# Four chained layers on eight cores: attentions, residuals, state read-out and dummy matmuls rewritten together

## The chip, the cores and the metric

The kernel runs on all 8 cores of one Trainium2 chip. Times are device microseconds (us) of the slowest core. Each core works alone on its own batches; nothing is exchanged. The engines are PE (TensorE matmul; PEld its weight load), DVE (VectorE), ACT (ScalarE), POOL (GpSimd) and SP (SyncE, which issues most DMAs).

## The reference

Four layers, the output of each being the input x of the next, on 32 batches of 64 rows x 256 channels, all in float32; ctx is a second input of the same shape:

```
layer 0: k,v = concat(ctx, x) @ kv_w + b;  q = x @ q_w + b            # 16 heads of 16, 128 keys
         a = softmax(mask(q k^T / 16)) v @ out_w + out_b + x
         x = gelu(rmsnorm(a)*w @ w1 + b1) @ w2 + b2 + x
layer 1: xa = ln(x); sx = shift(xa) - xa; t = tanh((xa + sx*maa_x) @ maa_w1)
         five mixes xa + sx*(maa + t_f @ maa_w2)  ->  w, k, v, r, g
         w = exp(-exp(decay + tanh(xw @ d1) @ d2)); S_t+1 = w S_t + k v^T   # 32 heads of 8, state 8x8
         y = r (u k v^T + S_t);  x += (groupnorm(y)*gn_w + gn_b) * silu(g) @ Wo
         x += sigmoid(xr2 @ fWr) * (relu(xk2 @ fWk)^2 @ fWv)
layer 2: x += attn(ln1(x), mask) @ w_ao + b;  x += attn(ln2(x), ctx) @ w_co + b
         x += gelu(ln3(x) @ w1 + b1) @ w2 + b2      # scores*mask - 10000*(1-mask), then softmax
layer 3: x + tanh(gate) * softmax(where(mask, Q K^T/4, -inf)) V @ Wo,  K,V from ln(ctx)
```

## The kernel before

Each core has 4 batches, as two **lanes** of 2 batches (128 rows). Both lanes run the whole program. Each engine's instruction stream is an interleaving of the two lanes' generators, written out by hand: the string `ORDER[engine]` names at each step the lane whose next piece is emitted. Inside an engine everything then runs in that order; between engines there are only semaphores. Each lane has four PSUM banks, taken in turn: `full` semaphores say that PE has written one, `free` semaphores that it has been drained.

All weights are loaded once (14.5 MB in the first 45 us). `BUSY` names stages before which PE runs bf16 matmuls of ones into a free bank, whose results nobody reads (`pe_busy`, L345): 80 in all, 10 of them ahead of the first data.

An attention runs so: K or Q is written twice, each copy with every second head zeroed ("eo"), so that a 32-row slice of it holds one head; scores go to four banks (L422/L428 in layer 0, each bank's mask first; L437/L441 elsewhere); DVE takes maxima (L915, L855), ACT or DVE subtract and ACT exponentiates (L1209, L1145, L1158); DVE sums (L789) and inverts (L791); POOL (L1327) or DVE (L796) multiply the 128x512 probabilities by the inverse; PE transposes them (L352), ACT copies them out (L1118), PE multiplies by V (L477), then by the output weights (L384); DVE adds the residual (L758). In the self and cross attention DVE multiplies the scores by the mask (L833), and the additive part is added by DVE for the first half (L845) and by POOL for the second (L1336).

In layer 1 the state runs as 4 units per lane of 128 partitions x 512: PE spreads v into a bank (L600/L602), DVE multiplies k in (L967) and scans in two halves (L970), POOL multiplies by r (L1391; the last unit DVE, L977). PE sums over the state (L652), DVE adds the bonus (L990), PE centres (L658), ACT squares and copies (L1260/61), PE makes variances (L665), DVE takes the inverse root by three Newton steps (L995 to L1004), PE spreads it back (L672), DVE forms yT (L1013/1016). The projections are L364, L377 and L393, the MLPs L497 and L506, the low-rank products L574/576, L590, L616 and L627.

## Time and profile before

| | us |
|---|---|
| median of 3 runs (223.59 to 227.68) | 227.25 |
| the profiled execution: span of its slowest core, core 0 | 225.2 |
| span of its fastest core, core 3 | 211.6 |
| PE busy, 1556 matmuls | 194.2 (86%) |
| DVE busy, 293 | 122.4 (54%) |
| ACT busy, 262 | 90.7 (40%) |
| POOL busy, 86 | 57.5 (26%) |

The profiled execution's own time is the 225.2 us from its first to its last instruction; it lies between the lowest and the highest run, 2.05 us under the median. Busy time is the time in which an instruction of the engine ran; a busy PE need not be fast, since the chip grants TensorE either 2.4 GHz (1.00 in the profile) or 1.2 GHz (0.50), and the same matmul takes about twice as long at the lower. The stages on core 0, both lanes together, are: layer 0 to 66.6 us, layer 1's time mix to 122, its channel mix to 133, self attention to 160.7, cross attention to 186.3, MLP to 201.7, layer 3 to the end.

### The profile page before, as it was taken

What the parts mean: (1) busy time and instruction counts of PE and PEld (TensorE: products, weight loads), DVE (VectorE), ACT (ScalarE), POOL (GpSimd) and SP (SyncE); (2) the same over time, 40 slices, a digit from 0 to 9 for tenths busy, and PEclk for the clock granted to TensorE, in tenths of its full rate; (3) what the DMA queues carried; (4) which work ended last, traced back from release to release, by engine and by line L of the source; (5) the groups of instructions that cost most, each with busy time, mean ns of one, the idle gap of its engine ahead of it and who ended that gap; (6) DMA issues with size and microseconds to landing.
All of it is one profiled execution on the core that took longest, in us unless ns stands there. A gap on an engine that the chain in (4) does not pass through costs nothing.

```text
span 225.2 us, 4180 instructions; the slowest of 8 cores (211.6 to 225.2 us)
## 1 busy us (share of the span) xinstructions
PE 194.2 (86%) x1556; PEld 145.9 (65%) x1556; DVE 122.4 (54%) x293; ACT 90.7 (40%) x262; POOL 57.5 (26%) x86
## 2 busy tenths in 40 slices
PE   6599999779997999995878799669758689999993
PEld 2587778569884878873337397536545459986662
DVE  0257582531355117799767656996487763007460
ACT  0063702966331523301011235873366846254342
POOL 1044060540403341973000123222232232001010
PEclk9679655899999555999796999985999969997859
DMA  6999999910000000000000000000000000000001
GB/s 104 314 300 279 336 389 366 342 55 3 0 0 0 4 0 0 3 0 0 1 0 0 3 0 4 0 1 3 0 3 0 3 0 0 3 0 1 3 0 47
DMA packets 5059, 14.46 MB, mean 64 GB/s; under 512 B 1744, under 2 KB 3504, under 8 KB 4400
## 3 DMA queue, kind: packets, MB, share of 16 engines
q1 hardware_dynamic: 4304, 13.13, 17.6%
q10 hardware_dynamic: 736, 1.08, 2.2%
q8 instruction: 12, 0.20, 0.3%
q14 instruction: 7, 0.06, 0.1%
HBM read 13.95 MB, written 0.26 MB: 63 GB/s over the span
## 4 chain that ended last, share of the span: by engine, by line
PE 58%; DVE 18%; ACT 9%; DVEq 5%; issue 4%; DMA 3%; POOL 1%; ACTq 0%
PE l_banks L497 7%; PE l_banks L384 7%; PE l_banks L506 6%; PE l_banks L428 6%; PE l_banks L352 6%; PE l_banks L364 6%; PE l_banks L377 4%; DMA w_a<-in_w_a 3%; DVE l_work L845 3%; PE l_banks L441 3%; ACT l_work L1118 2%; PE l_banks L345 2%; ACT l_work L1209 2%; PE l_banks L477 2%; ACT l_work L1145 2%
## 5 line engine op out<-in xcount | busy, mean ns | idle before, releaser
L1327 POOL TENSOR_TENSOR l_work<-l_work,l_small 128x512 f32<-128x512 f32 x12 | 12.5, 1042 | 55.2 <-DVE l_small L791 55.2
L345 PE MATMUL l_banks<-ones_bf 128*128 128x512 bf16 x80 | 24.8, 428 | 1.3 <-POOLq L1424 1.2
L1118 ACT COPY l_work<-l_banks 128x512 f32<-128x512 f32 x20 | 11.7, 609 | 21.9 <-PE l_banks L352 21.8
L352 PE MATMUL l_banks<-ident,l_work 128*128 128x128 f32 x80 | 16.0, 360 | 2.9 <-POOL l_work L1327 2.7
L1315 POOL TENSOR_TENSOR l_small<-l_small,scalars 128x1 f32<-128x1 f32 x10 | 5.5, 552 | 47.2 <-DVE l_small L748 47.2
L789 DVE TENSOR_REDUCE l_small<-l_work 128x8 f32<-128x512 f32 (+1 forms) x20 | 13.5, 676 | 6.5 <-ACT l_work L1209 4.0
L352 PEld LDWEIGHTS l_banks<-ident,l_work 128*128 128x128 f32 x80 | 12.7, 187 | 6.4 <-POOL l_work L1327 4.3
L345 PEld LDWEIGHTS l_banks<-ones_bf 128*128 128x128 bf16 x80 | 8.0, 107 | 10.2 <-issue 4.3
L428 PE MATMUL l_banks<-l_first,l_eo_l 32*128 32x128 f32 x64 | 13.8, 378 | 0.0
L1185 ACT ACTIVATE l_work<-l_banks,vecs 128x128 f32<-128x128 f32 x32 | 9.1, 368 | 11.4 <-PE l_banks L497 11.4
L428 PEld LDWEIGHTS l_banks<-l_first,l_eo_l 32*128 32x128 f32 x64 | 11.8, 271 | 2.9 <-issue 2.9
L364 PE MATMUL l_banks<-l_work,w_b 128*128 128x128 f32 x64 | 11.6, 347 | 0.0
L377 PE MATMUL l_banks<-l_inT,w_a 128*128 128x128 f32 (+1 forms) x32 | 8.4, 448 | 3.2 <-DMA w_a<-in_w_a 3.2
L364 PEld LDWEIGHTS l_banks<-l_work,w_b 128*128 128x128 f32 x64 | 10.5, 251 | 1.1 <-issue 0.8
L1209 ACT ACTIVATE l_work<-l_banks,l_small 128x128 f32<-128x128 f32 x32 | 9.2, 404 | 3.1 <-DVE l_small L915 3.1
L970 DVE TENSOR_TENSOR_SCAN l_work<-l_first,l_banks 128x256 f32<-128x256 f32 x16 | 10.1, 674 | 0.6
L1382 POOL TENSOR_TENSOR l_work<-l_work,l_xaS 128x256 f32<-128x256 f32 x10 | 6.7, 679 | 14.6 <-DVE l_work L955 14.0
L377 PEld LDWEIGHTS l_banks<-l_inT,w_a 128*128 128x128 f32 x32 | 7.2, 282 | 4.6 <-DMA w_a<-in_w_a 3.7
L967 DVE TENSOR_TENSOR l_banks<-l_banks,l_bk 128x512 f32<-128x512 f32 x8 | 5.6, 696 | 7.1 <-PE l_banks L602 6.6
L758 DVE TENSOR_TENSOR l_x<-l_banks,l_x 128x256 f32<-128x256 f32 x10 | 4.2, 421 | 9.2 <-PE l_banks L506 5.1
L855 DVE TENSOR_REDUCE l_small<-l_banks 128x8 f32<-128x512 f32 x4 | 2.8, 691 | 11.4 <-PE l_banks L441 11.4
L915 DVE TENSOR_REDUCE l_small<-l_banks 128x4 f32<-128x512 f32 x8 | 5.5, 690 | 5.7 <-PE l_banks L428 5.7
(207 smaller groups left out, 421.3 us busy)
## 6 DMA issues: line engine op xcount, KB each, us to landing
w_d<-in_w_d SPq DMA_DIRECT2D x1, 3072.0 KB, 24.2
w_am<-in_w_am SPq DMA_DIRECT2D x1, 2048.0 KB, 15.0
w_c<-in_w_c SPq DMA_DIRECT2D x1, 1792.0 KB, 13.8
w_b<-in_w_b SPq DMA_DIRECT2D x1, 1632.0 KB, 12.3
w_kv<-in_w_kv SPq DMA_DIRECT2D x1, 1024.0 KB, 16.1
rows<-in_rows SPq DMA_DIRECT2D x1, 640.0 KB, 9.4
consts<-in_consts SPq DMA_DIRECT2D x1, 514.0 KB, 9.2
l_inT<-in_inT SPq DMA_DIRECT2D x2, 256.0 KB, 7.4
```

The costliest lines, as they stand in the source:

```text
L345: pe.matmul(L.bk.all[:, i * BANK:(i + 1) * BANK].rearrange("p (n k) -> p n k", k=P), ones_bf[:, :], ones_bf[:, :].unsqueeze(1).to_broadcas ...
L352: ins = pe.transpose(t[:, i * P:(i + 1) * P], src, ident[:, :])
L364: ins = pe.matmul(o, w[:, ct, m * P:(m + 1) * P], r, start=(ct == 0), stop=(ct == CT - 1))
L377: ins = pe.matmul(o, w[:, ct, m * P:(m + 1) * P], r, start=(ct == 0), stop=(ct == CT - 1))
L384: ins = pe.matmul(t[:, 0:C], x(k), w[:, k, :], start=(k == 0), stop=(k == CT - 1))
L428: ins = pe.matmul(t[j][:, at:at + KX], L.eo[tag][q, m, b, :, :].rearrange("p r t -> p (r t)"), L.k0[q, m, b * KX:(b + 1) * KX], start=Fals ...
L497: ins = pe.matmul(t[:, i * T:(i + 1) * T], w1[:, ct, m * P:(m + 1) * P], L.xnT[:, ct, :], start=(ct == 0), stop=(ct == CT - 1))
L506: ins = pe.matmul(t[:, 0:C], L.hidden[:, k, :], w2[:, k, :], start=(k == 0), stop=(k == FT - 1))
L789: v.tensor_reduce(den, p, AX_X, ALU.add)
L1118: s.copy(out, src).then_inc(L.bk.free_sem(key), 1)
L1209: ins = s.activation(L.probs[u][:, i * KX:(i + 1) * KX], t[:, i * KX:(i + 1) * KX], ACT.Exp, bias=L.nmax[:, u, i:i + 1])
L1327: p.tensor_tensor(q, q, L.den[:, u, 0:n].unsqueeze(2).to_broadcast([P, n, BANK // n]), ALU.mult).then_inc(L.sig["normal"].sem, 1)
```

## The change

- **Attentions.** The inverse is no longer multiplied into the probabilities. They are transposed right after the exponential; DVE writes the 16 inverses of a row out to 128x256, PE transposes that (2 more transposes), ACT copies it out, and DVE multiplies by it when it drains the heads. In layer 0 the keys are now the spread operand, q is the stationary one, all masks come first, and the four 32-row slices of PE alternate. Layer 3's masks come first too. The additive mask is added on POOL alone.
- **Residuals and biases as products.** x goes into the output bank by a product with the identity, biases by a row of ones, v's bias through the output weights. BN_STATS reads the bank, ACT copies x out of it. The load of bias rows falls from 640 KB to 5 KB.
- **Time mix.** The lora and decay products start from xa itself with prescaled weights (made by POOL); the state is summed and centred in one chain of 8 full matmuls per lane, unit by unit, where before came L652, L990 and L658. The scan covers both halves at once; the last unit's product with k is on POOL, its bank copied by ACT. The bonus enters through the centring product, gn_b through two extra products. The inverse root takes 10 DVE operations, not 12.
- **Drains** on DVE, ACT and POOL become waits on a semaphore that the engine itself raises.
- **Dummies**: 14 instead of 80. ScalarE's tables are loaded by small activations ahead of need. `ORDER` is new for all engines, cross attention's k and v move into the time mix, the MLPs go in 4 pieces.

Instructions, before and after: PE 892 and 895 matmul instructions (without the dummies 812 and 881), DVE 295 and 274, ACT 268 and 288, POOL 90 and 85.

```diff
 BUSY = (
     {
-        "l0 q": 10, "l0 probsT 1": 1, "l0 hidden": 1, "ln1 normT": 2, "lora": 1, "var_y": 1, "rstd_rows": 9, "wo": 2,
-        "fk": 9, "self normT": 1, "self rows": 1, "cross scores": 6, "l3 q": 4, "l3 scores": 2, "proj maa_g": 3,
+        "l0 probsT 0": 1, "l3 heads": 1, "l3 rows": 4,
     },
     {
-        "l0 hidden": 1, "spread": 1, "var_y": 1, "rstd_rows": 5, "wo": 3, "self probsT 0": 6, "self rows": 1,
-        "cross scores": 2, "cross rows": 6, "l3 rows": 1,
+        "self normT": 2, "cross q": 2, "xT": 3, "l3 probsT 1": 1,
     },
 )
...
-            t = [pe_open(pe, L, tag, "scores", j, bank=j) for j in range(PT_)]
-            if first:
-                for j in range(PT_):
-                    pe.matmul(t[j].rearrange("p (m k) -> p m k", m=CT), share_bf[:, :],
-                              L.mask0.rearrange("p b k -> p (b k)").unsqueeze(1).to_broadcast([P, CT, G * KX]), start=True, stop=False)
-                    q = slice(32 * j, 32 * j + 32)
-                    for m in range(CT):
-                        for b in range(G):
-                            at = (m * G + b) * KX
-                            ins = pe.matmul(t[j][:, at:at + KX], L.eo[tag][q, m, b, :, :].rearrange("p r t -> p (r t)"),
-                                            L.k0[q, m, b * KX:(b + 1) * KX], start=False, stop=(m, b) == (CT - 1, G - 1))
-                    ins.then_inc(L.bk.full_sem((tag, "scores", j)), 1)
...
+                for m in range(CT):
+                    for j in units:
+                        q, t = slice(32 * j, 32 * j + 32), L.bk.tile((tag, "scores", j))
+                        for b in range(G):
+                            ins = pe.matmul(t[b * S:(b + 1) * S, m * 2 * KX:(m + 1) * 2 * KX], L.q[q, m, b * S:(b + 1) * S],
+                                            L.eo[tag][q, m, b, :, :].rearrange("p r t -> p (r t)"), start=False, stop=m == CT - 1)
...
+            if tag != "l3":
+                pe.matmul(t[:, 0:C], ident[:, :], L.x[:, :], start=True, stop=False)
...
+            pe.wait_ge(sig["inv"].sem, sig["inv"].at(ATT[tag] + 1))
+            t = pe_open(pe, L, tag, "inv", bank=3 if first else 0)
+            for c in range(2):
+                ins = pe.transpose(t[:, c * T:(c + 1) * T], L.xn[:, c * P:(c + 1) * P], ident[:, :])
...
-            t = pe_open(pe, L, "y")
-            for e in range(2):
-                for i in range(4):
-                    ins = pe.matmul(t[32 * i:32 * i + 32, 0:CT * T], state_sum[:, e, :], L.state[:, i, e, :], start=(e == 0), stop=(e == 1))
...
+            t = pe_open(pe, L, "yc", takers=2)
+            pe_taken(pe, L, "bonus")
+            pe.matmul(t[:, 0:CT * T], centre, flat(L.bonus), start=True, stop=False)
+            yield
+            pe.wait_ge(sums_ready.sem, sums_ready.at())
+            for i in range(4):
+                pe_busy(pe, L, f"y {i}", bank=(L.bk.turn + 1) % 4)
+                pe.wait_ge(sig["read"].sem, sig["read"].at(i + 1))
+                for e in range(2):
+                    ins = pe.matmul(t[:, 0:CT * T], sums_less_mean[:, 2 * i + e, :], L.state[:, i, e * MB * S:(e + 1) * MB * S],
+                                    start=False, stop=(i, e) == (3, 1))
...
+        def v_inverse(v, L, tag):
+            v.wait_ge(L.own_v.sem, L.own_v.n)
+            v.reciprocal(L.den, L.den).then_inc(L.own_v.sem, L.own_v.up())
+            v.wait_ge(L.own_v.sem, L.own_v.n)
+            v.tensor_copy(L.xn.rearrange("p (n d) -> p n d", d=D), L.den.unsqueeze(2).to_broadcast([P, NH, D])).then_inc(L.sig["inv"].sem, 1)
+        def v_heads(v, L, tag):
+            v.wait_ge(L.bk.taken_sem((tag, "inv")), L.bk.taken_at((tag, "inv")))
+            v.wait_ge(L.bk.full_sem((tag, "heads")), L.bk.full_at((tag, "heads")))
+            h = L.bk.tile((tag, "heads"))
+            v.tensor_tensor(L.headsT[:, 0, :], h[:, 0:T], L.inv_T[:, 0, :], ALU.mult).then_inc(L.sig["scaled"].sem, 1)
...
-                kv = bk.tile(key).rearrange("p (e n t) -> p e n t", e=2, t=S)
-                v.tensor_tensor(kv, kv, L.bk_[:, :, 0:S].unsqueeze(1).to_broadcast([P, 2, MB, S]), ALU.mult)
-                v.drain()
-                for e in range(2):
-                    ins = v.tensor_tensor_scan(L.state[:, i, e, :], flat(L.wS), bk.tile(key)[:, e * MB * S:(e + 1) * MB * S], 0.0,
-                                               ALU.mult, ALU.add)
...
+            def scan(i):
+                v.tensor_tensor_scan(L.state[:, i], flat(L.wS), L.state[:, i], 0.0, ALU.mult, ALU.add).then_inc(sig["scanned"].sem, 1)
...
-            p.tensor_tensor(q, q, c, ALU.add).then_inc(L.sig["added"].sem, 1)
+            for u in range(2):
+                p.wait_ge(L.bk.taken_sem((tag, "scores", 2 * u)), L.bk.taken_at((tag, "scores", 2 * u)))
+                q = L.probs[u].rearrange("p (n k) -> p n k", k=S)
+                p.tensor_tensor(q, q, c, ALU.add).then_inc(L.sig["added"].sem, 1)
+                yield
...
+                    p.tensor_scalar(W["maa_w1_own"][:, ct, :], W["maa_w1"][:, ct, :], rest[:, ct:ct + 1], None, ALU.mult).then_inc(own_p.sem, own_p.up())
...
-            sp.dma_start(rows[:, :], a["rows"].partition_broadcast(P)).then_inc(load["rows"].sem, 16)
...
+            sp.dma_start(bias_rows[0:1, :], a["rows"]).then_inc(load["rows"].sem, 16)
```

**First place: PE, layer 0's scores.** Before (L377 are q and k, L555 v, L422 the mask, L428 a bank's scores, 4 instructions of 128x128 a bank and lane; the first number pair is the output's shape, x the count):

```order
L345 MATMUL l_banks<-ones_bf 128x512 x10
L377 MATMUL l_banks<-l_inT,w_a 128x128 x4
L377 MATMUL l_banks<-l_inT,w_a 128x256 x4
L377 MATMUL l_banks<-l_inT,w_a 128x128 x4
L377 MATMUL l_banks<-l_inT,w_a 128x256 x4
L555 MATMUL l_banks<-w_a,l_inT 128x256 x8
L422 MATMUL l_banks<-l_mask,share_bf 128x512
L428 MATMUL l_banks<-l_first,l_eo_l 128x128 x4
L422 MATMUL l_banks<-l_mask,share_bf 128x512
L428 MATMUL l_banks<-l_first,l_eo_l 128x128 x4
L422 MATMUL l_banks<-l_mask,share_bf 128x512
L428 MATMUL l_banks<-l_first,l_eo_l 128x128 x4
```

Now (L399 k, L411 q, L639 masks, L478 scores, L490 v):

```order
L399 MATMUL l_banks<-l_inT,w_first 128x256 x4
L411 MATMUL l_banks<-l_inT,w_first 128x128 x4
L639 MATMUL l_banks<-l_mask,share_bf 64x512 x8
L399 MATMUL l_banks<-l_inT,w_first 128x256 x4
L411 MATMUL l_banks<-l_inT,w_first 128x128 x4
L478 MATMUL l_banks<-l_first,l_q 64x256 x16
L639 MATMUL l_banks<-l_mask,share_bf 64x512 x8
L478 MATMUL l_banks<-l_first,l_q 64x256 x16
L490 MATMUL l_banks<-w_first,l_inT 128x256 x4
```

The ten dummies are gone; 32 products of 256 columns per two lanes stand in place of 32 of 128, v comes after the scores, and the first lane's scores stand behind its masks and the other lane's k and q.

**Second place: DVE, cross attention.** Before (one lane, then the start of the other; L845 adds, L855 maximum, L860 shift, L789/L791 sum and inverse, L796 the multiplication):

```order
L833 TENSOR_TENSOR l_work<-l_banks,l_cross_m 128x512 x2
L845 TENSOR_TENSOR l_work<-l_work,l_cross_c 128x512
L855 TENSOR_REDUCE l_small<-l_work 128x8
L805 TENSOR_SCALAR l_xnT<-l_banks,vecs 128x128
L855 TENSOR_REDUCE l_small<-l_work 128x8
L860 TENSOR_TENSOR l_work<-l_work,l_small 128x512
L789 TENSOR_REDUCE l_small<-l_work 128x8
L791 RECIPROCAL l_small<-l_small 128x8
L789 TENSOR_REDUCE l_small<-l_work 128x8
L791 RECIPROCAL l_small<-l_small 128x8
L796 TENSOR_TENSOR l_work<-l_work,l_small 128x512
L833 TENSOR_TENSOR l_work<-l_banks,l_cross_m 128x512 x2
```

Now (L990 masks, L1000 maximum, L1006 shift, L940 sum, L945/L947 inverse and its copy, L954/L955 the heads):

```order
L1006 TENSOR_TENSOR l_work<-l_work,l_small 128x512
L990 TENSOR_TENSOR l_work<-l_banks,l_cross_m 128x512
L940 TENSOR_REDUCE l_small<-l_work 128x8
L990 TENSOR_TENSOR l_work<-l_banks,l_cross_m 128x512
L1000 TENSOR_REDUCE l_small<-l_work 128x8
L940 TENSOR_REDUCE l_small<-l_work 128x8
L945 RECIPROCAL l_small<-l_small 128x16
L947 COPY l_xn<-l_small 128x256
L1000 TENSOR_REDUCE l_small<-l_work 128x8
L1006 TENSOR_TENSOR l_work<-l_work,l_small 128x512
L954 TENSOR_TENSOR l_headsT<-l_banks,l_inv_T 128x128
L955 TENSOR_TENSOR l_headsT<-l_banks,l_inv_T 128x128
```

L845 and L796 are gone, one inverse with a 128x256 copy stands for two, and the two lanes alternate more finely.

**Third place: ACT, the last MLP and layer 3.** Before (L1185 GELU, L1145 exponential):

```order
L1185 ACTIVATE l_work<-l_banks,vecs 128x128 x8
L1104 ACTIVATE l_xnT<-l_banks,vecs 128x128
L1185 ACTIVATE l_work<-l_banks,vecs 128x128 x8
L1118 COPY l_xT<-l_banks 128x256
L1172 COPY l_q<-l_banks 128x256
L1145 ACT_TABLE_LOAD
L1145 ACTIVATE l_work<-l_banks,l_small 128x64 x8
```

Now (L1372 GELU, L1524 a small exponential, L1341 the scores' exponential):

```order
L1372 ACTIVATE l_work<-l_banks,vecs 128x128 x2
L1275 ACTIVATE l_xnT<-l_banks,vecs 128x128
L1524 ACT_TABLE_LOAD
L1524 ACTIVATE l_small<-ones_f 128x1
L1372 ACT_TABLE_LOAD
L1372 ACTIVATE l_work<-l_banks,vecs 128x128 x2
L1303 COPY l_x<-l_banks 128x256
L1303 COPY l_ctx_xn<-l_banks 128x128
L1316 COPY l_q<-l_banks 128x128
L1372 ACTIVATE l_work<-l_banks,vecs 128x128 x6
L1341 ACT_TABLE_LOAD
L1341 ACTIVATE l_work<-l_banks,l_small 128x64 x8
```

Lane 0's small exponential now stands before lane 1's last GELUs, so three table loads stand where one stood.

## Rows read from the trace of the kernel before

**Rows 1.** The page's head, and its part on the chain that ended last.

```profile
span 225.2 us, 4180 instructions; the slowest of 8 cores (211.6 to 225.2 us)
...
PE 58%; DVE 18%; ACT 9%; DVEq 5%; issue 4%; DMA 3%; POOL 1%; ACTq 0%
```

**Rows 2.** Spans and mean granted clock of two cores.

```profile
core 0: 225.2 us, clock 0.848
...
core 3: 211.6 us, clock 0.952
```

**Rows 3.** Core 0 by stage: us, busy PE, PEld, DVE, ACT, POOL, clock, DMA, GB/s.

```profile
20.00:36.50 16.50, 16.50 (x73) 12.51 (x72) 9.89 (x21) 5.13 (x17) 5.40 (x7) 0.63 0.99 340
...
66.60:91.00 24.40, 22.74 (x125) 17.64 (x126) 10.38 (x29) 7.94 (x23) 8.55 (x13) 0.65 0.00 1
91.00:113.50 22.50, 19.15 (x138) 12.82 (x137) 18.93 (x41) 3.07 (x9) 10.69 (x11) 0.92 0.00 1
...
133.00:160.70 27.70, 22.98 (x277) 17.25 (x276) 20.29 (x42) 16.82 (x48) 6.88 (x7) 0.88 0.01 2
160.70:186.30 25.60, 19.19 (x235) 13.02 (x235) 19.02 (x34) 15.34 (x45) 7.88 (x9) 0.93 0.01 1
...
201.70:222.60 20.90, 19.77 (x185) 13.13 (x183) 9.84 (x18) 8.40 (x26) 2.09 (x2) 0.76 0.02 7
```

**Rows 4.** Timeline, layer 0's scores and mask: start, us, engine, line, operation, count.

```profile
22.57 0.39 PE L422 MATMUL l_banks<-l_mask,share_bf 128*128 128x512 bf16 x1
22.89 1.15 PE L428 MATMUL l_banks<-l_first,l_eo_l 32*128 32x128 f32 x8
...
14.56 0.66 POOL L1343 TENSOR_SCALAR l_mask<-l_mask 128x128 bf16<-128x128 int32 x1 [1.65 <-DMA l_mask<-in_mask]
```

**Rows 5.** Windows within layer 0's scores, columns as in Rows 3.

```profile
20.00:24.00 4.00, 4.00 (x28) 3.10 (x27) 2.13 (x6) 2.30 (x8) 1.64 (x3) 1.00 0.96 252
24.00:28.00 4.00, 4.00 (x16) 3.11 (x16) 2.23 (x5) 2.58 (x11) 0.00 (x0) 0.54 0.97 358
```

**Rows 6.** Timeline of the time mix, columns as in Rows 4.

```profile
93.19 0.70 DVE L967 TENSOR_TENSOR l_banks<-l_banks,l_bk 128x512 f32<-128x512 f32 x1
...
93.97 1.26 DVE L970 TENSOR_TENSOR_SCAN l_work<-l_first,l_banks 128x256 f32<-128x256 f32 x2
...
107.65 0.19 DVE L1000 TENSOR_TENSOR l_yw<-l_yw 128x32 f32<-128x32 f32 x1
107.91 0.19 DVE L1002 SCALAR_TENSOR_TENSOR l_yw<-l_yw 128x32 f32<-128x32 f32 x1
```

**Rows 7.** Chain of waits at the end of the time mix: start, us, what.

```profile
103.65 0.44 DVE l_work L990
...
104.13 0.71 PE l_banks L658 x2
...
106.93 1.94 PE l_banks L652 x16
```

**Rows 8.** Timeline of the self attention.

```profile
136.37 0.74 PE L441 MATMUL l_banks<-l_eo_l,l_q 32*64 32x128 f32 x32
...
145.42 1.28 POOL L1336 TENSOR_TENSOR l_work<-l_work,self_c 128x512 f32<-128x512 f32 x1 [4.09 <-DVE l_work L833]
```

**Rows 9.** Chain of waits of the self attention.

```profile
145.57 1.68 DVE l_work L845
...
148.97 1.05 POOL l_work L1327
```

**Rows 10.** Groups by line: busy us, mean ns, idle before and its releaser.

```profile
L345 PE MATMUL l_banks<-ones_bf 128*128 128x512 bf16 x80 | 24.8, 428 | 1.3 <-POOLq L1424 1.2
```

**Rows 11.** Chain of waits of the last MLP.

```profile
190.05 1.73 PE l_banks L506 x8
```

**Rows 12.** Timeline of layer 3's start.

```profile
200.34 1.28 ACT L1145 ACT_TABLE_LOAD   x1
...
201.80 0.65 PE L441 MATMUL l_banks<-l_eo_l,l_q 32*64 32x128 f32 x8
```

More of the change, by code:

```diff
@@ new lines, in pe_attention @@
+            if first:
+                pe_busy(pe, L, "l0 v", bank=0)
+                pe.wait_ge(load["v0"].sem, load["v0"].at())
+                t = pe_open(pe, L, tag, "v", bank=0)
+                for b in range(G):
+                    for ct in range(CT):
+                        ins = pe.matmul(t[:, b * C:(b + 1) * C], L.inT[:, ct, b * KX:(b + 1) * KX], W["l0_v"][:, ct, :], start=(ct == 0), stop=(ct == CT - 1))
+                ins.then_inc(L.bk.full_sem((tag, "v")), 1)
+                yield
@@ new lines, in pe_attention @@
+            probs_T(units[0], 1)
+            yield
+            probs_T(units[1], 3 if first else 2)
+            yield
+            if first:
+                probs_T(3, 2)
+                yield
+                probs_T(2, 0)
+                yield
+            pe_busy(pe, L, tag + " heads", bank=1 if first else 3)
+            pe_taken(pe, L, tag, "v")
+            pads = sig["pads" if first else "va_pads"]
+            pe.wait_ge(pads.sem, pads.at())
+            pe_open(pe, L, tag, "heads", bank=1 if first else 3)
@@ new lines, in pe_attention @@
+            heads_half(0)
+            yield
+            pe_busy(pe, L, tag + " rows", bank=2 if first else 1)
+            takers = 2 if tag != "l3" else 1
+            t = pe_open(pe, L, tag, "rows", takers=takers, bank=2 if first else 1)
+            if first:
+                pe.matmul(t[:, C:C + 1], ones_f[0:1, :], eps[0:1, :], start=True, stop=True)
+                pe.wait_ge(sig["x_loaded"].sem, sig["x_loaded"].at())
+            elif tag != "l3":
+                pe.wait_ge(sig["bias"].sem, sig["bias"].at(BIAS[tag]))
@@ new lines, in pe_attention @@
+            if tag != "l3":
+                pe.matmul(t[:, 0:C], ident[:, :], L.x[:, :], start=True, stop=False)
+            if first:
+                pe.wait_ge(load["rows"].sem, load["rows"].at())
+                pe.wait_ge(load["o0"].sem, load["o0"].at())
+                pe.matmul(t[:, 0:C], ones_f[0:1, :], bias_rows[0:1, 0:C], start=False, stop=False)
+                for k in range(CT):
+                    pe.matmul(t[:, 0:C], vec("bv0", k).to_broadcast([P, P]), w_o[:, k, :], start=False, stop=False)
@@ L586, in mix @@
+            def mix(*names):
+                for name in names:
+                    pe_open(pe, L, "mix", name)
+                for ct in range(CT):
+                    for name in names:
+                        f, o = MIXES[name], L.bk.tile(("mix", name))
                         if f < 4:
@@ new lines, in pe_lane @@
+            pe_busy(pe, L, "mix")
+            pe_taken(pe, L, "lora")
+            mix("maa_w", "maa_v", "maa_k")
+            yield
+            pe_taken(pe, L, "lora g")
+            mix("maa_r")
+            yield
+            pe_busy(pe, L, "decay1")
+            t = pe_open(pe, L, "decay1")
+            for ct in range(CT):
+                pe.matmul(batches(t[0:S, 0:T]), W["decay_w1"][:, ct, :], L.xaS[:, ct, :, 1:S + 1], start=(ct == 0), stop=False)
+            pe_taken(pe, L, "mix", "maa_w")
@@ L666, in pe_lane @@
             ins.then_inc(L.bk.full_sem(("var_y",)), 1)
+            yield
+            t = pe_open(pe, L, "wo", "rows", takers=2)
+            pe_taken(pe, L, "l0m", "rows")
+            pe.matmul(t[:, 0:C], ident[:, :], L.x[:, :], start=True, stop=False)
+            pe.wait_ge(sig["bt"].sem, sig["bt"].at())
+            for k in range(CT):
+                pe.matmul(t[:, 0:C], L.bt[:, k, :], W["wo"][:, k, :], start=False, stop=False)
+            yield
+            pe.wait_ge(load["kv"].sem, load["kv"].at())
+            pe.wait_ge(sig["ctxT_loaded"].sem, sig["ctxT_loaded"].at())
+            ctxT = lambda ct: L.ctxT[:, ct, :]
+            pe_cols(pe, L, ("cross", "k"), W["l2_k2"], ctxT)
             yield
@@ L1189, in s_mix @@
[L1189 to L1194 removed]
+            if tag == "cross":
+                s.activation(L.warm, ones_f[:, 0:1], ACT.Gelu_apprx_tanh)
+                yield
```

1491 lines of the change are left out of this document (817 added, 674 removed), and 3 rows, old and new, of the table WEIGHTS.

## The prediction

> **What bounds it now.** I read first the page's head, the chain that ended last, and the cores' spans. The chain is PE for 58% and DVE for 18% [rows 1], so PE's own work comes first and DVE's second; ACT and POOL matter where they stand between two links. All cores do the same work, yet they take 211.6 to 225.2 us, and the clock goes with it, 0.952 against 0.848 [rows 2]: 13.6 us for 0.104, or 1.31 us per 0.01 of mean clock. That is the price of clock in this prediction.
>
> Then the stages [rows 3]. In layer 0's scores (20 to 36.5 us) PE is never idle, and its clock is 0.63: PE bounds it. From 66.6 to 91 PE is busy 22.7 of 24.4 us at 0.65, part of it with dummies. From 91 to 113.5 DVE is busy 18.9 of 22.5. The self and cross attention (53.3 us) have DVE busy 39.3 and PE 42.2, neither full: two lanes alternate, and each waits for the other. Layer 3 has PE busy 19.8 of 20.9 at 0.76. No stage after 49 us moves data, so DMA matters only at the start. The 80 dummies are 24.8 us of PE's busy time, 428 ns each [rows 10].
>
> **The change part by part.** The sum is made against the profiled execution, a span of 225.2 us; the median of the runs is 2.05 more, and I add that at the end. Record counts on PE are two to an f32 product.
>
> *Layer 0's scores.* Now 8 banks (4 per lane) of one mask and 4 products take 16.5 us. A mask starts 0.32 us ahead of its products, which take 1.15 us at full clock in one 32-row slice after the other [rows 4]. The self attention shows the other arrangement: 16 products of 128 columns (x32) that rotate over slices and column halves take 0.74 us in all [rows 8]. The changed kernel does that with 256 columns, so 2 x 0.74 = 1.5 us a lane, 3.0 for both. The 16 masks are 64 columns of the array wide; one by one they take 16 x 0.32 = 5.1 us, two side by side half of that, 2.6. So 16.5 becomes 5.6 to 8.1, a gain of 8.4 to 10.9; I take 9.7. If the slices did not rotate in time, see the rivals.
>
> *What PE gets in layer 0.* Residual, bias and v-bias products are 4 of 256 columns per lane for the attention and 2 for the MLP: 12, at 1.73/4 = 0.43 us [rows 11] 5.2 us. Four transposes of inverses at half of that are 0.9. Between nothing (they are issued ahead of the last data) and 6.1, I take all, since this stage has PE full. Ahead of the scores the masks are now wanted as soon as k and q are done, but POOL makes the first only at 14.56 + 0.66 us, after its load [rows 4]: 0 to 2 us of wait, against which stands the multiplication of POOL, 1.05 us as in [rows 9], that no longer lies between a lane's sum and its last transposes. These two I set equal. **Layer 0: -9.7 + 6.1 = -3.6, taken as -4 (-9 to +1).**
>
> *Scan.* One unit on DVE is a product of 0.70 and two scans, 1.26 together; from 93.19 to 93.97 + 1.26 = 95.23 that is 2.04, and 0.13 of gap to the next, 2.17 [rows 6]. Eight units are 17.4 us. One scan over both halves saves at most the second's start, so about 2.0 a unit; the last unit of each lane has its product on POOL and keeps 1.26 and a gap, 1.4. 6 x 2.0 + 2 x 1.4 = 14.8, **-2.5 (0 to -3)**, if POOL's product is there in time.
>
> *End of the time mix.* Per lane the chain loses L990 (0.44), L658 (0.71), L652 (1.94) [rows 7], and one of DVE's two operations on yT, again 0.44; of the 16 matmuls that replace L652, only the last unit's two stand behind the last scan, 0.86. Two of the twelve root operations go, each a pitch of 107.91 - 107.65 = 0.26 [rows 6]. That is 3.2 a lane. The lanes overlap, so one to two of them count: **-5 (-2 to -7).**
>
> *PE's additions in the time mix.* Sixteen products for the sums and two to centre the bonus are 18 x 0.43 = 7.7 us where two of L652 and two of L658 stood, 5.3 [rows 7]; residuals and gn_b are 6 x 0.43 = 2.6, and cross attention's k and v (some 3 us by the same rate per column) come here from elsewhere. They stand in waits for DVE, which is the busier engine from 91 to 113.5, and where dummies stood. Covered: 0; if DVE stopped being the later one, up to +5. POOL now computes the 128x1024 sum table (two to three times L1336's 1.28 for 128x512, [rows 8]) and prescales the lora weights in front of it; both wait for their loads and stand ahead of lane 0's rstd on POOL. They are done under layer 0's MLP: 0, uncovered +3. **Time mix together: -7.5 (-12 to +2).**
>
> *Channel mix.* The residual enters before, relu's square is halved over engines: **-2 (-3 to 0).**
>
> *Self and cross attention.* In the self attention's chain the addition (1.68, with POOL's beside it) and POOL's multiplication (1.05) are two links [rows 9]; DVE's own multiplication is a third, of the order of the product in [rows 6], 0.70. Per lane and attention the change takes DVE's addition and multiplication off (2.4) and puts on a 128x256 copy and two 128x128 multiplications (0.44 for 256 columns as L990 in [rows 7], and between that and the 0.19 of 32 columns in [rows 6] 2 x 0.3, 1.0 in all), with POOL's addition of 1.28 twice where it stood once. A lane's first maximum now waits for POOL's 1.28 in place of DVE's 1.68. So DVE gains about 1.4 and the chain 1.05 + 0.4 + 0.7, minus two transposes and a copy that lie beside the heads. Four such attentions (two lanes each) at 2.2 to 2.8 are 9 to 11; the residual additions of 0.42 and their waits give 4 x 0.4 more, PE's own additions (per attention 1 product and 2 transposes, 0.9) take 3.5. **-9 (-13 to -3).**
>
> *Last MLP and layer 3.* PE is full in the MLP: two residual products are +0.86, and three table loads of 1.28 [rows 12] stand where one stood, the first of them behind the last GELUs. **+1 (0 to +4).** In layer 3 a lane's scores are 4 banks of 0.65 us of products, each behind its mask [rows 12], 2.6 and the masks; with all masks first the products rotate and take 0.74 [rows 8], so 1 to 1.9 a lane is gained. With POOL's 1.05 and DVE's 0.7 gone from the tail: **-3.5 (-6 to -1).**
>
> *Drains.* A dependent operation of 0.19 starts 0.26 after the one before with a drain between [rows 6], so at most 0.07 is to be had from each: I count 0. The Trainium skill (VectorE: DVE Perf Modes, The DRAIN you can't avoid) says that the pipeline is emptied between dependent operations whatever signals them; the trace agrees, with 0.07 us left over.
>
> Sum: -4 - 7.5 - 2 - 9 + 1 - 3.5 = -25, a span of 200.2.
>
> *The clock.* 66 dummies go. Where PE is then idle for stretches the clock can fall. Bounds: 0, and the whole of what separates cores 0 and 3 the other way, 13.6. Dummies don't guarantee it now either: the clock was 0.65 from 66.6 to 91 with them, and fell from 1.00 to 0.54 at 24 us while PE was busy for all 4 us with 32-row products [rows 5]. Those products now go. I take 2 points lost, +2.6, so 202.8, and with 2.05 **205 us**.
>
> By the Trainium skill (TensorE: Matmul & The Clock Gate, Part 1: The HAM clock gate) the throttled clock is the default, and only activity of the array releases it; in Part 4 it adds that transposes do not count as busy in the same way. The trace agrees in so far as full busy time did not keep the clock [rows 5]; by that rule the case C below is what the loss of dummies brings.
>
> **The rivals.**
> A, the forecast: 205.
> B, the clock holds as on core 3, since waits are shorter and the 32-row products gone: 202.8 at a clock of 0.93 to 0.95, 10 to 13 less, so **about 192**. For it: one core in eight had it all along. Against: the 66 dummies.
> C, PE cools in the attentions and the time mix: there 0.88 to 0.93 [rows 3] falls by 0.2 over 95 of 200 us, 0.09 to 0.10 of the mean, +12: **about 216**. For it: DVE and POOL set the pace there, so PE waits longer as its own work gets shorter.
> D, PE's additions (about 20 us in all) or products that don't run side by side eat the gain: if layer 0's scores take the slice-by-slice time, 8 banks x 2 x 1.15 us at full clock = 18.4 + masks 3.8, that alone is +15: **about 220 to 226**.
> E, slower than before: the same cooling everywhere. The place is every wait of PE from 50 us on, the price 1.31 us per 0.01; it is slower than 231.8 when the mean clock is below 0.83 - (231.8 - 205)/131 = 0.62, that is when PE is at 1.2 GHz three quarters of the time. Then **about 238**. Core 0's own 66.6 to 91, at 0.65, shows that a stage can be like that; no other after 49 us is.
>
> **The numbers.** A 0.52, B 0.17, C 0.18, D 0.08, E 0.05. A measurement of this kernel tells 2%, 4.5 us, from no change: faster is below 222.7, slower above 231.8. Faster are A, B, C and a third of D, 0.89; I give 0.87, same 0.08 (most of D), slower 0.05. A's own range is 196 to 213. 188 to 220 holds A, most of B and C: 0.8.
>
> **What would show it.** Right, step by step: layer 0's scores and masks in under 8.5 us of PE; the first lane's bank of centred y written within 1 us after the last read-out; no DVE operation between POOL's addition and the maximum; self and cross attention together near 44 us. C or E: granted clock under 0.8 in the attentions. D: scores rows near 0.14 us a product. A miss elsewhere: a wait for POOL ahead of the time mix, or the GELU and exponential tables in the chain of waits.

## The result, and the profile after

The changed kernel takes **195.03 us** (median of 4 runs, 193.75 to 195.74) against 225.43 for the kernel before in the same session; the ratio is 0.870, 95% interval 0.863 to 0.877. Ratios compare runs at like clock only, so they need not be those of the medians. The forecast was 205, the range 188 to 220. The time lies in the stated range, 10 us under the forecast. It lies below the forecast's own range of 196 to 213 and 3 us above rival B's 192.

The head, the clock slices and the chain of the page of after (slowest core: core 6):

```profile
span 193.2 us, 4141 instructions; the slowest of 8 cores (188.8 to 193.2 us)
PE 165.5 (86%) x1604; PEld 132.1 (68%) x1604; DVE 110.4 (57%) x272; ACT 95.0 (49%) x281; POOL 59.4 (31%) x81
PEclk9975699999999999999799999999999999999999
PE 63%; issue 12%; POOL 12%; ACT 7%; DVE 4%; POOLq 0%; DVEq 0%
```

Against [rows 1], DVE has all but left the chain of work that ended last (18% to 4%) and POOL has come into it (1% to 12%). "issue", time in which an engine waited for nothing that the profile shows, has grown from 4% to 12%; 14.4 of its 23 us are POOL's wait for a load at the start (experiment 8). PE is busy for the same 86%, yet almost everywhere at full clock: after the first fifth only one slice is below 9. Spans and clocks of cores:

```profile
core 2: 193.2 us, clock 0.947
core 3: 188.9 us, clock 0.964
core 6: 193.2 us, clock 0.965
```

Every core now has about what only core 3 had in [rows 2]. That makes the kernel before's core 3 (0.952) and core 3 of after (0.964) a comparison at nearly equal mean clock; stage by stage the clocks differ, as the lines further down show. The ends of stages are read from the first or last row of that stage in each trace:

| us | before, core 0 | before, core 3 | after, core 3 | after, core 6 |
|---|---|---|---|---|
| layer 0's first mask on PE | 19.8 | 20.1 | 12.8 | 17.8 |
| its last score | 36.5 | 36.0 | 21.2 | 27.1 |
| layer 0's last product | 66.5 | 66.0 | 59.6 | 65.5 |
| first scan | 84.8 | 79.6 | 69.0 | 74.9 |
| last scan's end | 106.0 | 98.8 | 93.5 | 99.5 |
| self attention's first score | 136.4 | 128.4 | 117.3 | 123.2 |
| cross attention's first score | 162.5 | 152.4 | 139.8 | 144.2 |
| last MLP's first product | 186.1 | 175.4 | 156.6 | 160.9 |
| layer 3's first score | 201.8 | 191.2 | 169.7 | 174.0 |
| end | 223.1 | 209.4 | 186.7 | 191.0 |

On core 3, at nearly equal mean clock, the change is worth 209.4 - 186.7 = 22.7 us. The slowest core went from 225.2 to 193.2, 32.0; the other 9.3 are the spread between the slowest core and core 3, 13.6 us before and 4.3 now. Before, that spread came with the clock.

The stages of before's core 3 from layer 0's scores to the last MLP (columns as in [rows 3]):

```profile
36.00:66.00 30.00, 26.48 (x278) 22.83 (x277) 11.15 (x30) 18.09 (x54) 8.42 (x17) 0.95 0.45 155
66.00:79.60 13.60, 11.39 (x89) 8.18 (x88) 6.55 (x22) 5.59 (x16) 6.54 (x10) 1.00 0.01 2
79.60:98.80 19.20, 16.84 (x141) 13.26 (x140) 17.64 (x29) 5.17 (x16) 12.35 (x13) 1.00 0.00 1
98.80:128.40 29.60, 22.66 (x155) 14.39 (x154) 20.60 (x72) 5.74 (x16) 2.92 (x5) 1.00 0.00 1
128.40:152.40 24.00, 18.00 (x253) 13.80 (x252) 18.75 (x36) 15.82 (x46) 6.58 (x7) 1.00 0.01 2
152.40:175.40 23.00, 16.28 (x224) 11.29 (x225) 17.86 (x30) 14.21 (x43) 7.61 (x9) 1.00 0.00 1
```

and of after's core 3, with layer 0 behind its scores in the first line:

```profile
21.20:59.60 38.40, 38.32 (x354) 31.41 (x355) 18.97 (x47) 20.83 (x67) 9.92 (x18) 1.00 0.63 209
59.60:69.00 9.40, 9.40 (x86) 8.34 (x86) 5.18 (x16) 5.75 (x19) 2.39 (x4) 1.00 0.00 0
69.00:93.50 24.50, 20.61 (x144) 17.37 (x142) 17.80 (x19) 6.80 (x19) 23.12 (x19) 0.93 0.00 1
93.50:117.30 23.80, 23.55 (x187) 19.05 (x186) 17.93 (x63) 12.14 (x35) 4.99 (x8) 1.00 0.01 2
117.30:139.80 22.50, 19.54 (x241) 15.34 (x240) 15.24 (x36) 13.68 (x41) 6.36 (x8) 0.92 0.01 2
139.80:156.60 16.80, 13.92 (x193) 9.67 (x191) 12.94 (x30) 12.73 (x37) 7.45 (x8) 0.90 0.00 1
```

The self and the cross attention on core 6 of after, where the clock stayed up:

```profile
123.20:144.20 21.00, 18.05 (x244) 14.02 (x243) 15.23 (x36) 13.70 (x41) 6.45 (x8) 1.00 0.01 2
144.20:160.90 16.70, 12.50 (x191) 8.58 (x190) 12.90 (x30) 12.70 (x37) 7.39 (x8) 1.00 0.00 1
```

Three things stand in these lines. Behind the last scan PE was busy 22.7 of 29.6 us and is now busy 23.6 of 23.8: the waits are gone and PE is full, in part with cross attention's k and v, which stood in the self attention before (130.1 to 138.8) and stand here now (95.9 to 104.7). From the first to the last scan the stage has become longer, 19.2 to 24.5, and POOL, busy 12.4 us before, is busy 23.1 of the 24.5. Layer 0 behind its scores is full on PE and takes 38.4 us, where before it took 30.0 (36.0 to 66.0) with v, about 4 us, already done.

### The profile page after: what moved, and what is told of

Same layout as the page of the kernel before. It is cut to its first block, busy times and chain, and to the rows that moved or that the text cites. A ratio compares the mean times of both kernels' runs of the same rounds, so it can differ in the third digit from the quotient of the medians.

```text
span 193.2 us, 4141 instructions; the slowest of 8 cores (188.8 to 193.2 us)
## 1 busy us (share of the span) xinstructions
PE 165.5 (86%) x1604; PEld 132.1 (68%) x1604; DVE 110.4 (57%) x272; ACT 95.0 (49%) x281; POOL 59.4 (31%) x81
## 4 chain that ended last, share of the span: by engine, by line
PE 63%; issue 12%; POOL 12%; ACT 7%; DVE 4%; POOLq 0%; DVEq 0%
PE l_banks L590 8%; PE l_banks L606 7%; PE l_banks L399 5%; PE l_banks L506 4%; PE l_banks L766 4%; POOL l_work L1618 3%; PE l_banks L411 3%; ACT l_work L1341 3%; POOL l_work L1616 3%; PE l_banks L427 3%; PE l_banks L526 3%; POOL l_work L1571 2%; PE l_banks L490 2%; POOL l_work L1631 2%; PE l_banks L575 2%
## 5 line engine op out<-in xcount | busy, mean ns | idle before, releaser
L940 DVE TENSOR_REDUCE l_small<-l_work 128x8 f32<-128x512 f32 (+1 forms) x20 | 13.1, 677 | 1.0 <-ACT l_work L1341 1.0
L411 PE MATMUL l_banks<-l_work,w_b 128*128 128x128 f32 x64 | 9.4, 292 | 3.7 <-POOL l_work L1618 3.5
L1372 ACT ACTIVATE l_work<-l_banks,vecs 128x128 f32<-128x128 f32 x32 | 9.7, 367 | 5.7 <-PE l_banks L590 5.6
L1105 DVE TENSOR_TENSOR_SCAN l_work<-l_first,l_work 128x512 f32<-128x512 f32 x8 | 11.6, 1464 | 0.3
L411 PEld LDWEIGHTS l_banks<-l_work,w_b 128*128 128x128 f32 x64 | 8.0, 196 | 4.8 <-POOL l_work L1618 4.5
L399 PE MATMUL l_banks<-l_inT,w_first 128*128 128x256 f32 x16 | 7.3, 636 | 4.7 <-DMA w_first<-in_w_k 4.7
L639 PE MATMUL l_banks<-l_mask,share_bf 128*64 128x512 bf16 x16 | 3.0, 509 | 8.1 <-POOL l_mask L1577 8.1
L1631 POOL TENSOR_TENSOR l_work<-l_work,l_first 128x512 f32<-128x512 f32 x6 | 9.8, 1652 | 0.0
L399 PEld LDWEIGHTS l_banks<-l_inT,w_first 128*128 128x128 f32 x16 | 5.1, 331 | 6.5 <-issue 5.4
L910 DVE TENSOR_SCALAR l_xn<-l_x,l_small 128x256 f32<-128x256 f32 x10 | 4.5, 448 | 7.7 <-ACT l_x L1308 4.2
L766 PE MATMUL l_banks<-l_work,w_first 128*128 128x256 f32 x32 | 8.8, 418 | 0.0
L1341 ACT ACTIVATE l_work<-l_work,l_small 128x64 f32<-128x64 f32 x32 | 8.1, 334 | 1.3 <-DVE l_small L1000 1.3
L590 PE MATMUL l_banks<-l_xnT,w_d 128*128 128x128 f32 x64 | 8.1, 277 | 0.1
L590 PEld LDWEIGHTS l_banks<-l_xnT,w_d 128*128 128x128 f32 x64 | 7.7, 192 | 0.6 <-ACT l_xnT L1275 0.5
L590 PE MATMUL l_banks<-l_xnT,w_m 128*128 128x128 f32 x64 | 8.0, 276 | 0.1
```

Source lines behind the costliest of these rows:

```text
L399: ins = pe.matmul(o, w[:, ct, m * P:(m + 1) * P], r, start=(ct == 0), stop=(ct == CT - 1))
L411: ins = pe.matmul(o, w[:, ct, m * P:(m + 1) * P], r, start=(ct == 0), stop=(ct == CT - 1))
L590: ins = pe.matmul(t[:, i * T:(i + 1) * T], w1[:, ct, m * P:(m + 1) * P], L.xnT[:, ct, :], start=(ct == 0), stop=(ct == CT - 1))
L766: ins = pe.matmul(t[:, 0:CT * T], sums_less_mean[:, 2 * i + e, :], L.state[:, i, e * MB * S:(e + 1) * MB * S], start=False, stop=(i, e) == ...
L940: v.tensor_reduce(L.den[:, n * u:n * u + n], L.probs[u].rearrange("p (n k) -> p n k", n=n), AX_X, ALU.add).then_inc(L.own_v.sem, L.own_v.up())
L1105: v.tensor_tensor_scan(L.state[:, i], flat(L.wS), L.state[:, i], 0.0, ALU.mult, ALU.add).then_inc(sig["scanned"].sem, 1)
```

## The experiments

All 12 runs have their own runs of the kernel before beside them (226.9, 226.2 and 226.5 us in the three sessions).

**1. What the dummies were worth.** Before without any:

```diff
-BUSY = ({"l0 q": 10, ...}, {"l0 hidden": 1, ...})    # 80
+BUSY = ({}, {})
```

> The kernel before, with none of its 80 dummy matmuls; nothing else changes. Theory (the dummies stand mostly in PE's waits and hold the clock up a little): 225 becomes 224 to 234, the slowest core's clock falls below 0.85 in the attentions and in the time mix. Rival (they were dead work on the path, and the changed kernel gained by leaving them out): 205 to 218, with the clock no lower.

Measured 235.85 us, ratio 1.045 (1.024 to 1.065), clocks 0.80 to 0.84. Stages of its slowest core, 7:

```profile
66.00:91.00 25.00, 21.85 (x119) 17.20 (x119) 11.29 (x32) 8.63 (x26) 6.59 (x10) 0.69 0.00 1
113.50:144.00 30.50, 20.39 (x107) 15.91 (x108) 18.16 (x61) 5.95 (x16) 2.91 (x5) 0.73 0.00 1
169.00:193.00 24.00, 16.79 (x211) 13.11 (x200) 17.85 (x30) 14.32 (x43) 7.32 (x9) 0.79 0.00 1
```

PE is busy for 67% and 70% of the last two, and the clock is 0.73 and 0.79 there. The rival falls: the dummies were no dead weight, they held the clock up and gave 9 us.

**2. The changed kernel without its 14**, by the same edit:

> The changed kernel without its 14 dummies. Theory (the clock of the changed kernel comes from its own dense work, 0.96 with or without them): 193 to 197, clock within 0.02. Rival (the 14 sit where they hold the clock of the last stages): 198 to 208, with stretches at 1.2 GHz in self, cross attention or layer 3.

195.03 us, ratio 0.865 (0.848 to 0.881), clocks 0.953 to 0.972. The 14 do nothing measurable.

**3. The changed kernel with the old table of 80**, the 10 of the first q at the start:

> The changed kernel with the table of dummies of the kernel before (80, at the stages of the same names; the 10 at the first q stand at the start). Theory (PE's own work fills the changed kernel and keeps 0.96 without dummies, so they only add work): 197 to 206 with the clock no higher, the part on the path being the 9 + 5 at rstd_rows, 9 at fk and 6 at the attentions. Rival (dummies still buy clock): 191 to 195.

206.05 us, ratio 0.918 (0.904 to 0.931), clocks 0.967 to 0.991, a little above the changed kernel's 0.947 to 0.973. The 80 dummies are 23.4 us of PE's time and make the kernel 11 longer, where PE has no waits to hide them: on core 5 it is 29.5 us from the last scan to the self attention, against 23.7 on core 6 of after. The same table gives 9 us to one kernel and costs the other 11.

**4. Layer 0's scores alone, in the kernel before.** Masks first, slices in turn:

```diff
-                for j in range(PT_):
-                    pe.matmul(mask into t[j])
-                    for m, b: pe.matmul(t[j], slice j)
+                for j in range(PT_):
+                    pe.matmul(mask into t[j])
+                for m, b:
+                    for j in range(PT_): pe.matmul(t[j], slice j)
```

> The kernel before, with layer 0's scores alone rearranged: a lane's four masks first, then the 32-row products with the four slices of PE in turn. Theory (most of what layer 0 gained is the slices running side by side, and the clock fell there because one slice at a time was busy): scores stage 16.5 us becomes 7 to 9, the clock does not fall at 24 us, in all 212 to 219. Rival (the stage is bound by the loads of weights and by v's bank, so that a faster score only waits later): layer 0 still ends near 66 us and the whole is 223 to 227.

Measured 217.66 us as a median of 6 that reach from 211.2 to 231.7, too wide for a verdict by itself. The profiled run, the fastest of the six, shows layer 0: it ends at 57.2, 58.8 and 59.7 us on cores 5, 0 and 7 where it ended at 66, and clocks are 0.92 to 0.975. On core 7 (timeline, start and duration first):

```profile
19.71 1.03 PE L421 MATMUL l_banks<-l_mask,share_bf 128*128 128x512 bf16 x4
20.67 1.17 PE L428 MATMUL l_banks<-l_first,l_eo_l 32*128 32x128 f32 x32
```

A lane's 32 records take 1.17 us; in [rows 4] 8 records took 1.15. This one reordering gets layer 0 done as early as the changed kernel does (59.6 on core 3), with nothing else rebuilt. Behind the scores PE now waits for POOL's multiplication, 3.8 us in four waits on core 7, which it did not on core 3 of before.

**5. Without dummies on top of that:**

> The kernel before with layer 0's scores rearranged (masks first, slices in turn) and without its 80 dummies. Theory (the kernel before has waits of PE that need the dummies, whatever layer 0 does): the clock falls back to 0.80 to 0.88 and the time is 218 to 230, 5 or more above the run with dummies. Rival (only the 32-row stage had pulled the clock down, dummies are not needed once it is gone): 203 to 213, clock 0.92 or more.

227.66 us, ratio 1.028 (1.018 to 1.038), clocks 0.80 to 0.86. The theory holds: the kernel before needs dummies for its later waits whatever layer 0 does. That the changed kernel does without them is therefore not owed to its scores alone.

**6. Is it the turning of slices?** In the changed kernel, slice after slice (shortened):

```diff
-                for m in range(CT):
-                    for j in units:
+                for j in units:                  # in two halves of two slices
+                    for m in range(CT):
```

> The changed kernel with layer 0's score products slice after slice (the two column halves still alternate); masks stay first. Theory (slices side by side are what makes 32 products of 256 columns take 1.05 us a lane): a lane's products take 3.4 us or more at full clock, 7 at the lower, in all 200 to 207, and the clock falls there as in the kernel before. Rival (the order of the slices matters little, the gain is in q as stationary operand and in the masks): 194 to 197.

194.24 us, ratio 0.862 (0.847 to 0.877): no loss. The 32 records take 1.16 us against 1.12. My theory fell: there, with the masks first, the order of the slices does not matter.

**7. Masks first, but slices one after another**, in the kernel before:

```diff
-                for j in range(PT_):
-                    pe.matmul(mask into t[j])
-                    for m, b: pe.matmul(t[j], slice j)
+                for j in range(PT_):
+                    pe.matmul(mask into t[j])
+                for j in range(PT_):
+                    for m, b: pe.matmul(t[j], slice j)
```

> The kernel before with a lane's four masks first and the 32-row products then slice after slice, as before. The changed kernel's products had not become slower slice after slice, so two readings stand. Theory (a full-height mask between two slices keeps them apart; without it the next slice starts while one is under way, in any order): a lane's 16 products take 1.2 to 2.5 us, the stage 8 to 10 of 16.5, in all 210 to 219. Rival (what counts is that consecutive products go to different slices): 3.5 to 4.5 us a lane, stage 13 to 15, the clock falls at 24 us, in all 221 to 226.

214.78 us, ratio 0.976 (0.958 to 0.993), clocks 0.951 to 0.992. A lane's whole group reads 2.82 us; in the window from 19 us on core 3 its first 30 records:

```profile
19.67 1.03 PE L421 MATMUL l_banks<-l_mask,share_bf 128*128 128x512 bf16 x4
20.62 2.59 PE L428 MATMUL l_banks<-l_first,l_eo_l 32*128 32x128 f32 x30
```

and its stage of scores (columns as in [rows 3]):

```profile
19.70:28.00 8.30, 8.30 (x81) 6.68 (x79) 6.87 (x16) 5.04 (x18) 4.40 (x6) 1.00 1.00 289
```

So 4 x 1.15 = 4.6 us became 2.82 by taking the masks out from between, and 1.17 by turning the slices as well. For a lane's products neither expectation was right (1.2 to 2.5, and 3.5 to 4.5), and both parts count. For layer 0's end and for the clock the masks' part is enough: layer 0 ends at 58.4 us on core 3, and the clock stays at 1.00 with PE busy all the time and one slice after another, where it fell to 0.54 with masks between the slices [rows 5]. So it was not one slice at a time that pulled the clock down, as experiment 4's theory had it. In the changed kernel only two products follow each other on one tile, not four; that may be why the order had nothing left to give there, and no run shows it.

**8. The mask that comes late.** On core 6 of after, PE stands idle from 9.7 us to its first mask. Timeline (in brackets the idle time before and what ended it):

```profile
16.71 0.24 POOL L1667 TENSOR_SCALAR self_c<-self_m 128x64 f32<-128x64 f32 x1 [14.44 <-DMA self_m<-in_self_mask]
17.03 0.67 POOL L1577 TENSOR_SCALAR l_mask<-l_mask 128x128 bf16<-128x128 int32 x1
17.75 1.92 PE L639 MATMUL l_banks<-l_mask,share_bf 128*64 128x512 bf16 x8 [8.05 <-POOL l_mask L1577]
```

The mask that layer 0 needs first stands on POOL behind one that the self attention needs 100 us later, whose load comes last on ACT's queue. The edit (shortened):

```diff
-            p.wait_ge(load["self_mask"].sem, ...)
-            p.tensor_scalar(self_c[:, :], self_m[:, :], ...)
             emit("POOL", ...)                # the same two lines now in lane 0, behind its rstd
-    "POOL": "001011...
+    "POOL": "010011...
```

> The changed kernel, where POOL computes the self attention's scaled mask (it waits for a small load on ACT's queue until 11.7 to 16.7 us) behind layer 0's masks, and lane 1's mask ahead of lane 0's rstd. Theory (PE stands idle from about 10 us to the first mask at 12.8 to 17.8 us because of that one wait): first mask product at 9 to 11 us, the cores' spans come closer together, in all 189 to 193. Rival (the mask's own load is as late, or PE then waits for the other lane's input): first mask product not ahead of 12 us, 193 to 196.

191.51 us (189.51 to 194.75), ratio 0.852 (0.838 to 0.866). Core 1, the slowest:

```profile
8.48 0.67 POOL L1577 TENSOR_SCALAR l_mask<-l_mask 128x128 bf16<-128x128 int32 x1 [6.22 <-DMA l_mask<-in_mask]
11.89 1.05 PE L639 MATMUL l_banks<-l_mask,share_bf 128*64 128x512 bf16 x8
```

PE starts its masks as soon as q is done, at 9.1 to 11.9 us on the eight cores where it was 12.7 to 17.8. Cores span 184.4 to 187.7 us in this run, the fastest of its five, where after had 188.8 to 193.2.

**9. The same with DVE's statistics later:**

```diff
-    "DVE": ("000111...
+    "DVE": ("001101...
```

> The same, and on DVE both lanes' k and q of layer 0 ahead of the statistics of ctx, which wait for a load until 16.8 us. Theory: another 0 to 2 us where lane 1's k halves had waited behind that load, 187 to 193. Rival: the statistics, now later, hold up layer 3's norm and POOL: as the run without it, or 1 us more.

192.59 us, ratio 0.860 (0.844 to 0.875): nothing more, so nothing shows that PE waited for lane 1's k.

**10. Two table loads less in the last MLP:**

```diff
             yield from s_mlp(s, L, "m", "l2_b1")
-            s.activation(L.warm, ones_f[:, 0:1], ACT.Exp)
+            if L.i == 1:
+                s.activation(L.warm, ones_f[:, 0:1], ACT.Exp)
```

> The changed kernel without lane 0's small exponential behind its last GELUs, so that one load of the GELU table and one of the exponential's less stand in the last MLP. Theory (PE sets the pace there and has ACT's next halves in time): 193.5 to 195.5, no change. Rival (the two loads of 1.28 us hold up lane 1's GELUs and with them PE): 191 to 193.5.

195.45 us, ratio 0.871 (0.859 to 0.883): no change. In after PE is busy 13.09 of 13.1 us from 160.9 to 174.0 on core 6; ACT's loads are hidden.

**11. POOL or DVE between the scans.** The early masks of experiment 8, and the last unit's product with k on DVE:

```diff
-            p.tensor_tensor(st, st, bk, ALU.mult).then_inc(kv3)
+            v.tensor_tensor(st, st, bk, ALU.mult).then_inc(kv3)
```

> The changed kernel with the early masks (191.5 in its own run), and the last unit's product with k on DVE in place of POOL. Theory (POOL is the later engine in the time mix, its operations take 1.4 to 2.1 us beside DVE's scans where 0.7 to 1.3 stand alone): the time from the first to the last scan, 24.6 us, falls by 1 to 3, in all 188 to 190.5. Rival (DVE is as full, so the product only changes places): 191 to 193.

192.32 us, ratio 0.859 (0.852 to 0.867); on core 3, 24.45 us from first to last scan against 24.57. The product only changed places: taking one product off POOL does not undo the longer stage.

**12. The multiplication of the probabilities**, cut to one element a row in the kernel before:

```diff
-            p.tensor_tensor(q, q, inverse, ALU.mult).then_inc(normal)
+            p.tensor_tensor(q[:, 0, 0:1], q[:, 0, 0:1], inverse[:, 0:1], ALU.mult).then_inc(normal)     # and DVE's alike
```

> The kernel before, where POOL and DVE multiply only one element a row of the probabilities by the inverse (the multiplication is left out of the computation, its semaphores stay). Theory (the multiplication is a link of each lane's chain in four attentions): 8 times 0.6 to 1.1 us less, 217 to 222. Rival (the other lane's work fills that time): 224 to 227.

This leaves the multiplication out, and the kernel then computes something else. 222.3 us (219.2 to 223.4), 4.2 under the kernel before, without an interval. That is just outside the theory's range of 217 to 222, and nearer to it than to the rival's 224 to 227: it speaks for a link of the chain, part of whose time was filled by the other lane. The rest of what the attentions gained is not separated by a run.

## Why the prediction was right or wrong

The stages are compared on core 3 of both kernels unless another is named.

**Layer 0, -4 (-9 to +1).** It is -6.4 on core 3 and -1.0 between the slowest cores. The scores went as worked out: masks and products of both lanes are 1.92 + 1.05 + 2 x 1.12 = 5.2 us, where 5.6 to 8.1 was said (1.12 us a lane where 1.5 was said). The added products were said to cost 6.1. Behind the scores PE's busy time without v grew by about 8 us (26.5 to 38.3, less 4 for v), of which 3.5 fill what had been waits; no run takes these products out. The mask's wait, 0 to 2 us, was the miss in size: 2.41 us on core 3 and 8.05 on core 6. I had put layer 0's mask first on POOL and missed the mask of the self attention ahead of it in that queue.

**Time mix, -7.5, and channel mix, -2.** Together -4.7 (66.0 to 128.4 is 62.4, 59.6 to 117.3 is 57.7). The end came out: 29.6 to 23.8 us behind the last scan, although 4.2 us of cross attention's k and v now stand in it. The mis-sized term is the scan, -2.5 with +3 at most for POOL: from layer 0's end to the last scan's it is +1.1 (32.8 to 33.9). To the first scan it is 4.2 faster, from there to the last 5.3 slower. Part of that is a shift: eight of POOL's 128x256 mixing products now stand behind the first scan, where five did. The rest is that the chain there runs through POOL, whose operations have grown; by their times alone its 19 operations in this stretch would take some 17 us (an estimate from the rows of this trace), and they take 23.1. Rows of after, core 6:

```profile
74.37 0.73 POOL L1616 TENSOR_TENSOR l_work<-l_work,l_inT 128x256 f32<-128x256 f32 x1
...
76.80 1.57 DVE L1105 TENSOR_TENSOR_SCAN l_work<-l_first,l_work 128x512 f32<-128x512 f32 x1
77.26 1.64 POOL L1616 TENSOR_TENSOR l_work<-l_work,l_inT 128x256 f32<-128x256 f32 x1
```

What I left out is that the changed scan reads both its operands from SBUF, where the old one read one of them from a PSUM bank. On core 3 of before, POOL's product runs beside two scans and neither takes longer than alone. DVE's product L977 there, whose operands both lie in SBUF, takes 1.12 us beside POOL and 0.69 without, and POOL's product beside it 0.94 for 0.68:

```profile
86.64 1.26 DVE L970 TENSOR_TENSOR_SCAN l_work<-l_first,l_banks 128x256 f32<-128x256 f32 x2
86.64 1.26 POOL L1391 TENSOR_TENSOR l_work<-l_work,l_first 128x512 f32<-128x512 f32 x1
...
88.02 1.12 DVE L977 TENSOR_TENSOR l_work<-l_work,l_first 128x512 f32<-128x512 f32 x1
...
88.73 0.94 POOL L1382 TENSOR_TENSOR l_work<-l_work,l_xaS 128x256 f32<-128x256 f32 x1
...
98.90 0.69 DVE L977 TENSOR_TENSOR l_work<-l_work,l_first 128x512 f32<-128x512 f32 x1
```

In after the scans read 1.25 to 1.69 us, and POOL's 128x256 products up to 1.64 for 0.73; its products with r have a mean of 1.65 us (L1631), on before's core 3 1.27. The Trainium skill (GPSIMD Engine Reference, section 1, Specifications) says that POOL shares its SBUF interfaces with DVE and contends with DVE instructions that have two SBUF inputs. The two traces agree; no run here moved the scan's operand back, so this cause is read from the rows and not shown by an edit. Experiment 11 fits it without singling it out: on DVE the product has two SBUF operands as well, took 1.10 us beside POOL and 0.68 without, and the stage was no shorter. The range of this stage was also added up wrongly: its parts give -10 to +6, not -12 to +2.

**Self and cross attention, -9 (-13 to -3).** -1.5 and -6.2, -7.7 together; but there core 3 of after has a clock of 0.92 and 0.90 where before's has 1.00. On core 6 of after, at 1.00 in both, they take 21.0 and 16.7, which is -3.0 and -6.3. The forecast's own terms give 7.1 to 9.1, of which it took the upper end. The sum is near it, but it is not all owed to what the forecast added up: cross attention's k and v left these stages for the time mix, for which the forecast took nothing off here, and most of layer 3's k and v moved from the cross into the self attention or ahead of it. So the split between the two, and the size of the attentions' own gain, stay open. The sign of being right, the two together near 44 us, reads 39.3 us on core 3 and 37.7 on core 6, with this moved work in it.

**Last MLP +1 and layer 3 -3.5.** The stages overlap more than before, so only their sum reads well: 34.0 to 30.1, -3.9 where -2.5 was said. The table loads cost nothing (experiment 10).

**Sum.** -25 was worked out, -22.7 is measured on core 3. That is closer than its parts: from layer 0's end to the last MLP -18.5 was said and -12.4 came (109.4 to 97.0), and layer 0 and the end gave 3.8 more than was said. To that extent the closeness of the sum is luck.

**The clock, +2.6 (0 to 13.6).** This is the step that failed, in its sign, and its bounds left no room for a gain. The slowest core went from 0.848 to 0.965 (core 6) or 0.947 (core 2), and its distance from core 3 shrank by 9.3 us where 2.6 were to be lost. The 11.9 us between the two, less the 2.3 by which the sum was too large, are the distance between the forecast's span of 202.8 and the measured 193.2. What happened is rival B, for B's reasons (shorter waits, no 32-row products between masks), and I gave it 0.17. That the time lies in the range is owed to the range having been drawn wide enough for B. Experiment 1 shows my fear to be right for the kernel before, 9 us lost without dummies; experiments 2 and 3 show it wrong for the changed one. What I did not weigh: the change itself takes PE's waits away, so that PE is busy 23.6 of 23.8 us behind the last scan, and the clock needs no help where its own work is dense. Layer 0's share is shown by experiments 4 and 7: with full-height masks out from between the 32-row products, cores have 0.92 to 0.99 in the profiled runs, later stages unchanged and with dummies. Experiment 5 shows that this share alone does not do without dummies. The Trainium skill (TensorE: Matmul & The Clock Gate, Part 1: The HAM clock gate) says that activity releases the throttle; experiments 1 and 2 agree, 0.80 to 0.84 in the kernel in which PE waits more and 0.95 to 0.97 in the one in which it waits less, both without a dummy.

**Drains, 0.** In the chain of the inverse root operations of 0.19 now start 0.22 to 0.23 apart, where it was 0.26 [rows 6]:

```profile
100.59 0.19 DVE L1152 TENSOR_TENSOR l_yw<-l_yw 128x32 f32<-128x32 f32 x1
100.82 0.19 DVE L1154 SCALAR_TENSOR_TENSOR l_yw<-l_yw 128x32 f32<-128x32 f32 x1
```

About 0.04 us each, or some 0.4 us over the ten operations of a lane's inverse root (an estimate from these rows); no run changes the drains alone.

## What to carry to other kernels

Dummy matmuls were worth here what PE's waits were: weigh them again after every change that shortens waits, by one run with none. Look for full-height products between products on 32 rows of the array before anything is rebuilt: here the 32-row products ran faster, and the clock held, once the masks were out from between them, and that one reordered loop had layer 0 done as early as its whole rewrite. In a hand-written order, look at what each queue holds ahead of the first thing that the busiest engine needs; two moved lines and two swapped steps of POOL's order gave 3.5 us here between medians of different sessions (191.5 for 195.0, ratios to before 0.852 and 0.870, whose intervals overlap by a little), the lowest median of this study.
